# Summing the state outputs of a Mamba block on GpSimd and VectorE instead of TensorE, and moving small evacuations from VectorE to ScalarE

**Trace summary.** One profiled execution on the slowest core, in us unless ns is written; L12 is line 12 of the kernel. 1 busy time (PEld: TensorE's weight loads), 2 busy tenths in 40 slices (PEclk: granted clock), 3 DMA queues, 4 the chain that ended last, 5 costly groups with the idle time before them and its releaser, 6 DMA issues.

```text
span 162.5 us, 2646 instructions; the slowest of 8 cores (160.1 to 162.5 us)
## 1 busy us (share of the span) xinstructions
PE 142.6 (88%) x869; PEld 118.6 (73%) x869; DVE 119.0 (73%) x211; ACT 89.2 (55%) x167; POOL 94.3 (58%) x83
## 2 busy tenths in 40 slices
PE   7998479999879498569999999699999999999980
PEld 5676368565427376457999898588889999999970
DVE  1557799999799599998499899761557566687632
ACT  4249999877969259821521216308436666655510
POOL 1590699999999999920499562735913034230001
PEclk9999857999999959965999999999999999999999
DMA  4790189969299889000000000000000000000101
GB/s 93 213 368 24 27 150 232 83 187 265 91 128 264 200 234 244 24 0 0 0 2 4 0 0 0 0 4 0 0 0 6 0 0 4 0 0 2 36 0 32
DMA packets 11405, 11.84 MB, mean 73 GB/s; under 512 B 1208, under 2 KB 7544, under 8 KB 11392
## 3 DMA queue, kind: packets, MB, share of 16 engines
q1 hardware_dynamic: 11088, 11.57, 29.3%
q10 hardware_dynamic: 304, 0.11, 0.4%
HBM read 11.35 MB, written 0.33 MB: 72 GB/s over the span
## 4 chain that ended last, share of the span: by engine, by line
PE 47%; issue 13%; DMA 11%; DVE 11%; POOL 9%; ACT 4%; SPq 1%; POOLq 1%; DVEq 0%; ACTq 0%
DMA b_rep<-bc_dram 9%; PE ps_m L550 7%; POOL state L1194 7%; PE ps_g L518 4%; PE ps_g L519 4%; PE ps_g L522 4%; PE ps_u L522 4%; PE ps_u L519 4%; PE ps_u L518 4%; DVE state L959 4%; PE ps_y L351 3%; PE ps_y L469 3%; DMA bc_dram<-bc_raw 2%; DVE sg L922 2%; PE ps_m L546 1%
## 5 line engine op out<-in xcount | busy, mean ns | idle before, releaser
L1194 POOL TENSOR_TENSOR state<-u,b_rep 128x512 f32<-128x512 f32 x31 | 39.6, 1305 | 1.4 <-ACT b_rep L736 1.3
L789 ACT ACTIVATE sg<-ps_g 128x512 f32<-128x512 f32 x32 | 19.0, 597 | 36.8 <-PE ps_g L522 35.5
L1056 DVE TENSOR_TENSOR hm<-sg,ps_u 128x512 f32<-128x512 f32 x32 | 21.9, 684 | 20.3 <-PE ps_u L522 12.9
L1219 POOL TENSOR_TENSOR w_lo<-w_stage,w_hi 128x1024 fp32r<-128x1024 f32 x8 | 19.3, 2418 | 14.9 <-ACT w_hi L777 14.9
L518 PE MATMUL ps_g<-x_hi,w_lo 128*128 128x256 f32 x64 | 21.9, 343 | 1.2 <-DVE x_hi L1041 1.2
L1226 POOL TENSOR_TENSOR wd_lo<-w_down,wd_hi 128x512 fp32r<-128x512 f32 x8 | 10.9, 1376 | 18.2 <-ACT wd_hi L783 18.2
L519 PE MATMUL ps_g<-x_hi,w_hi 128*128 128x256 f32 x64 | 18.3, 286 | 0.0
L522 PE MATMUL ps_g<-x_lo,w_hi 128*128 128x256 f32 x64 | 18.3, 286 | 0.0
L522 PE MATMUL ps_u<-x_lo,w_hi 128*128 128x256 f32 x64 | 18.0, 282 | 0.0
L519 PE MATMUL ps_u<-x_hi,w_hi 128*128 128x256 f32 x64 | 18.0, 282 | 0.0
L518 PE MATMUL ps_u<-x_hi,w_lo 128*128 128x256 f32 x64 | 18.0, 281 | 0.0
(11 more groups left out here) (181 smaller groups left out, 356.6 us busy)
## 6 DMA issues: line engine op xcount, KB each, us to landing
b_rep<-bc_dram SPq DMA_DIRECT2D x12, 256.0 KB, 6.4
w_stage<-wg SPq DMA_DIRECT2D x8, 256.0 KB, 4.9
w_stage<-wu SPq DMA_DIRECT2D x8, 256.0 KB, 6.1
w_down<-wd SPq DMA_DIRECT2D x8, 256.0 KB, 6.6
state<-conv_rows SPq DMA_DIRECT2D x1, 512.0 KB, 6.4
w_sb<-w SPq DMA_DIRECT2D x2, 256.0 KB, 7.0
xf<-x SPq DMA_DIRECT2D x2, 128.0 KB, 3.9
win_sb<-win SPq DMA_DIRECT2D x2, 128.0 KB, 4.5
```

The source lines that it names most:

```text
L789: fn(sg[:, p % 2, :], ps_g[p % 2][:, :], ACT.Silu).then_inc(silu_ready, 1)
L1056: tt(hm[:, p % 2, :], sg[:, p % 2, :], ps_u[p % 2][:, :], ALU.mult).then_inc(hm_ready, 1)
L1194: tt(both(state[:, n, :]), both(u[:, c, :]), twice(b_rep[:, q % B_RING, tile(n % 2)]), ALU.mult).then_inc(w_ready, 1)
L1219: tt(w_lo[:, e, :, :], w_stage[:, e % STAGE_RING, :, :], w_hi[:, e, :, :].bitcast(F32), ALU.subtract).then_inc(w_lo_made, 1)
```

**Timings so far.**

| | before |
|---|---|
| device time, median of 3 runs | 164.53 us (163.89 to 164.53) |
| profiled execution | 164.31 us |
| its span, slowest core | 162.5 us (all cores: 160.1 to 162.5) |
| mean granted TensorE clock, that core | 0.947 |
| TensorE busy | 142.6 us (88%) |
| VectorE busy | 119.0 us (73%) |
| ScalarE busy | 89.2 us (55%) |
| POOL busy | 94.3 us (58%) |

**Reference program.**

```python
x = x + mamba(layernorm(x))            # DM=128, d_inner=256, 16 states
x = x + relu(layernorm(x) @ w1.T + b1) @ w2.T + b2
x = layernorm(x0 + x)
# dense sum over 8 experts, FFN 512
acc = sum_e (silu(x @ Wg[e]) * (x @ Wu[e])) @ Wd[e]
out = layernorm(x + acc)

# inside mamba, for each of the 16 states n:
h_n[t] = exp(dt[t] * A_n) * h_n[t-1] + dt[t] * B_n[t] * xc[t]
y[t]   = sum_n C_n[t] * h_n[t] + D * xc[t]
y      = y * silu(z);  return y @ out_proj.T
```

**Patch.** The y of chunk 1 is no longer summed by a tree on POOL and VectorE with four matmuls against the identity into PSUM. POOL adds states 1 to 11 into `state[0]` and 13 and 14 into `state[12]`, one after the other; VectorE adds D * x to the first total, then `state[12]`, then `state[15]`, and gates. ScalarE takes over hT, the relus and the high part of x of chunk 0 from VectorE. The decay of state 15 of chunk 1 goes to the PSUM bank of y, which is now free, and all four tables of places are new.

```diff
-PE_AT = {"spread_c 2": -2.5, "sum_quad 0": 0.25, ..., "sum_quad 1": 6.75, "sum_quad 2": 10.25, "sum_quad 3": 10.75,
-         "out_proj": 11.25, "turn_h": 12.75, ... "turn_x": 15.25, "turn_y": 23.25}
+PE_AT = {"spread_c 2": -2.5, "spread_c 3": 0.75, ... "spread_c 7": 6.75, "out_proj": 11.25, "turn_h": 12.75,
+         ... "turn_x": 15.75, "turn_y": 25.75}
 DVE_AT:
-         "scan 6": -3.6667, "read 4": -3.3333, "read 5": -2.6667, "scan 7": -2.3333, "add_quad 0": -0.75,
-         "scan 8": -0.5, "scan 9": -0.25, "scan 10": 0.5, "read 6": 1.3333, "read 7": 1.6667, "read 8": 2.2,
-         "scan 11": 2.4, "read 9": 2.6, "read 10": 2.8, "scan 12": 3.5, "read 11": 4.3333, "add_quad 1": 4.6667,
-         "read 12": 5.5, "scan 13": 6.2, "scan 14": 6.4, "read 13": 6.6, "add_quad 2": 6.8, "read 14": 7.5,
-         "scan 15": 8.25, "read 15": 8.5, "add_quad 3": 8.75, "gate": 9.5, ...
+         "read 4": -3.6667, "scan 5": -3.3333, "scan 6": -1.6667, "read 5": -1.3333, "scan 7": -0.75, "read 6": -0.5,
+         "scan 8": -0.25, "scan 9": 0.5, "scan 10": 1.3333, "read 7": 1.6667, "read 8": 3.25, "scan 11": 3.5,
+         "read 9": 3.75, "scan 12": 4.5, "scan 13": 5.25, "read 10": 5.5, "read 11": 5.75, "scan 14": 6.1429,
+         "scan 15": 6.2857, "read 12": 6.4286, ... "read 15": 6.8571, "dx": 7.5, "add_late": 9.3333, "gate": 9.6667, ...
 ACT_AT (from -8.72 on the decays of chunk 1 with the work taken over between them):
+         ..., "decay 3": -6.76, "head_h": -6.48, "decay 9": -6.2, "head_relu 0": -5.92, "head_relu 1": -5.64,
+         "head_relu 2": -5.36, "decay 4": -5.08, "head_relu 3": -4.8, "decay 10": -4.52, ... "decay 14": -2.84,
+         "head_x": -2.56, "decay 15": -2.28, "split_hi 5": 3.5, ...
 POOL_AT:
-           "split_lo 2": 1.5, "rsqrt 1 0": 7.25, "split_lo 3": 7.5, "split_lo 4": 7.75, "second 0": 11.3333,
-           "rsqrt 2 0": 11.6667, "first 0": 12.25, "split_lo 5": 12.5, "first 1": 12.75, "first 2": 13.25,
-           "second 1": 13.5, "second 2": 13.75, "first 3": 14.5, "split_lo 6": 15.0714, ...
+           "split_lo 2": 0.5, "rsqrt 1 0": 6.5, "split_lo 3": 7.3333, "split_lo 4": 7.6667, "acc 1": 8.25,
+           "rsqrt 2 0": 8.5, "acc 2": 8.75, "acc 3": 9.3333, "acc 4": 9.6667, "acc 5": 10.3333, "acc 6": 10.6667,
+           "acc 7": 11.5, "acc 8": 12.5, "acc 9": 13.5, "acc 10": 15.0526, "acc 11": 15.1053,
+           "split_lo 5": 15.1579, "acc 13": 15.2105, "acc 14": 15.2632, "split_lo 6": 15.3158, ...
+BANKED = [2, 3, 4, 5, 6, 15]
-    LATE, DA_RING = range(7, NS), NS - 7
+    LATE = range(7, NS - 1)
+    DA_RING = len(LATE)
 TensorE:
-            def sum_quad(r):
-                if r == 0:
-                    pe.wait_ge(scanned, NS + LATE.start)
-                pe.wait_ge(quad_added, r + 1)
-                mm(ps_y[:, :], ident[:, :], state[:, 4 * r, :], start=(r == 0), stop=(r == NR - 1)).then_inc(y_summed, 1)
 ScalarE, exps:
-                elif n == 2:
+                elif n == BANKED[0]:
                     act.wait_ge(y_zeroed, 1)
-                elif n not in LATE:
-                    act.wait_ge(scanned, NS + n)
+                elif n in BANKED:
+                    act.wait_ge(scanned, NS + BANKED[BANKED.index(n) - 1] + 1)
 ScalarE, new:
+            def before_pairs(start, end):
+                for name, numbers in placed(ACT_AT, start, end):
+                    if name == "decay":
+                        exps(1, *numbers)
+                    if name == "split_hi":
+                        split_hi(*numbers)
+                    if name == "head_h":
+                        evac2(0, ps_u[0])
+                    if name == "head_relu":
+                        relu(0, *numbers, (ps_g[1], ps_u[1], ps_m, ps_u[0])[numbers[0]])
+                    if name == "head_x":
+                        split_x(0, ps_g[1])
 VectorE:
-            def add_quad(r):
-                dve.wait_ge(first_added, r + 1)
-                if r == NR - 1:
-                    dve.wait_ge(read_out, TOTAL)
-                    tt(state[:, 4 * r + 2, :], state[:, 4 * r + 2, :], state[:, 4 * r + 3, :], ALU.add).then_inc(second_added[1], 1)
-                    dve.wait_ge(second_added[1], 1)
-                else:
-                    dve.wait_ge(second_added[0], r + 1)
-                tt(state[:, 4 * r, :], state[:, 4 * r, :], state[:, 4 * r + 2, :], ALU.add).then_inc(quad_added, 1)
+            def dx():
+                dve.wait_ge(acc_made, NS - 5)
+                dve.wait_ge(out_done, 1)
+                for t in range(NT):
+                    stt(y2[:, tile(t)], xc[:, 1, tile(t)], col("D", t), state[:, 0, tile(t)], ALU.mult, ALU.add).then_inc(dx_added, 1)
+            def add_late():
+                dve.wait_ge(acc_made, NS - 3)
+                dve.wait_ge(dx_added, NT)
+                tt(y2[:, :], y2[:, :], state[:, NS - 4, :], ALU.add).then_inc(late_added, 1)
+            def gate1():
+                dve.wait_ge(read_out, TOTAL)
+                dve.wait_ge(late_added, 1)
+                tt(y2[:, :], y2[:, :], state[:, NS - 1, :], ALU.add).then_inc(late_added, 1)
+                dve.wait_ge(late_added, 2)
+                dve.wait_ge(sz_ready, NCH)
+                tt(y2[:, :], y2[:, :], sz[:, 1, :], ALU.mult).then_inc(y2_ready, 1)
...
-            evac2(0, ps_u[0])
-            beside(-7, -6)
-            for f, src in enumerate((ps_g[1], ps_u[1], ps_m, ps_u[0])):
-                relu(0, f, src)
-                beside(-6 + 0.5 * f, -5.5 + 0.5 * f)
+            beside(-7, -4)
...
-            high_x(0, ps_g[1])
 POOL:
-            def add(r, first, s):
-                n = 4 * r + first
-                pool.wait_ge(read_out, NS + n + 2)
-                tt(state[:, n, :], state[:, n, :], state[:, n + 1, :], ALU.add).then_inc(s, 1)
+            def acc(k):
+                total = 0 if k < NS - 4 else NS - 4
+                pool.wait_ge(read_out, NS + k + 1)
+                since(pool, acc_made, k - 1 - (k > NS - 4))
+                tt(state[:, total, :], state[:, total, :], state[:, k, :], ALU.add).then_inc(acc_made, 1)
```

More of the change, by code:

```diff
@@ L31 @@
 PACKED = _at
-PE_AT = {"spread_c 2": -2.5, "sum_quad 0": 0.25, "spread_c 3": 1.6667, "spread_c 4": 1.8333, "spread_c 5": 3.25,
[3 rows of a table removed]
-DVE_AT = {"scan 0": -10.5, "scan 1": -9.5, "read 0": -8.6667, "read 1": -8.3333, "scan 2": -7.6667,
[7 rows of a table removed]
[L49 to L52, removed]
@@ L54 @@
-POOL_AT = {"split_lo 2": 1.5, "rsqrt 1 0": 7.25, "split_lo 3": 7.5, "split_lo 4": 7.75, "second 0": 11.3333,
[5 rows of a table removed]
-DECAYS = [list(range(16)), [0, 1, 7, 2, 8, 9, 3, 10, 4, 11, 12, 5, 13, 6, 14, 15]]
+PE_AT = {"spread_c 2": -2.5, "spread_c 3": 0.75, "spread_c 4": 3.6667, "spread_c 5": 3.8333, "spread_c 6": 4.75,
+         "spread_c 7": 6.75, "out_proj": 11.25, "turn_h": 12.75, "ffn1 0": 13.1667, "ffn1 1": 13.3333,
+         "ffn2 0": 13.6, "ffn1 2": 13.7, "ffn2 1": 13.8, "ffn1 3": 13.9, "ffn2 2": 14.1667, "ffn2 3": 14.3333,
+         "turn_x": 15.75, "turn_y": 25.75}
@@ new lines @@
+DVE_AT = {"scan 0": -10.5, "scan 1": -9.5, "scan 2": -8.5, "read 0": -7.6667, "read 1": -7.3333, "scan 3": -6.4,
[7 rows of a table added]
+ACT_AT = {"decay 0": -8.72, "decay 1": -8.44, "decay 7": -8.16, "split_hi 3": -7.88, "split_hi 4": -7.6,
+          "decay 2": -7.32, "decay 8": -7.04, "decay 3": -6.76, "head_h": -6.48, "decay 9": -6.2,
+          "head_relu 0": -5.92, "head_relu 1": -5.64, "head_relu 2": -5.36, "decay 4": -5.08,
+          "head_relu 3": -4.8, "decay 10": -4.52, "decay 11": -4.24, "decay 5": -3.96, "decay 12": -3.68,
+          "decay 13": -3.4, "decay 6": -3.12, "decay 14": -2.84, "head_x": -2.56, "decay 15": -2.28,
+          "split_hi 5": 3.5, "split_down 0": 9.3333, "split_down 1": 9.6667, "split_hi 6": 10.5,
+          "turned_h": 11.25, "split_hi 7": 11.5, "relu 0": 11.75, "split_down 2": 12.25, "relu 1": 12.5,
+          "relu 2": 12.75, "relu 3": 13.3333, "split_down 3": 13.6667, "high_x": 15.5, "split_down 4": 16.5,
+          "take_sum": 17.5, "split_down 5": 18.5, "split_down 6": 20.5, "split_down 7": 27.5}
@@ L64, in placed @@
+POOL_AT = {"split_lo 2": 0.5, "rsqrt 1 0": 6.5, "split_lo 3": 7.3333, "split_lo 4": 7.6667, "acc 1": 8.25,
[6 rows of a table added]
+DECAYS = [list(range(16)), sorted(range(16), key=lambda n: ACT_AT[f"decay {n}"])]
+BANKED = [2, 3, 4, 5, 6, 15]
 def placed(table, start, end):
@@ L85, in build @@
     STAGE_RING, B_RING, B_SPREAD = 3, 4, 3
-    LATE, DA_RING = range(7, NS), NS - 7
+    LATE = range(7, NS - 1)
+    DA_RING = len(LATE)
     NQ = NS // 2
-    NR = NS // 4
     TOTAL = NCH * NS
@@ L221, in build @@
         bc_rows = [sem(f"bc_rows{c}") for c in range(NCH)]
-        w_first, dA_ready, w_ready, scanned, read_out, y_summed, dx_added, first_added, second_added, quad_added = (
+        w_first, dA_ready, w_ready, scanned, read_out, y_summed, dx_added, acc_made, late_added = (
```

(40 more changed lines are left out.)

**Effect.** The kernel now needs 4.9% more time.

| | before | after |
|---|---|---|
| device time, median | 164.21 us (163.52 to 164.53, 4 runs) | 172.94 us (171.31 to 173.05, 4 runs) |
| ratio | | 1.049, 95% interval 1.038 to 1.059 |
| profiled execution | 164.31 us | 172.92 us |
| its span, slowest core | 162.5 us | 171.1 us |
| its cores | 160.1 to 162.5 us | four at 158.1 to 160.1, four at 168.0 to 171.1 us |

The kernel became 4.9% slower. The median hides two groups of cores, so the spans and clocks of all cores come first: the span in us and the mean granted clock of TensorE.

A forecast was written before the change was run, and what follows sets the result against it. TensorE was taken to bound the expert loop and VectorE the stretch before it. Gains not adding, VectorE's 2.8 + 2.0 + about 1.2 = 6.0 us less gave 158.5 us, between 155.5 and 162.5.

The forecast's parts named there:

- Before the loop VectorE decides, and moving 2.8 us off it and the root 1.2 us forward shortens the stretch: Stretch before the expert loop: VectorE, busy 14.77 of 15.25 us, sets when x_hi is ready; gains 2.8 and about 1.2 us.
- By VectorE 6.0 us less up to the output projection: From 56 to 105 us, counted by VectorE's work, the stretch shrinks by 2.8 + 2.0 + about 1.2 = 6.0 us.
- 29 us for VectorE: Expert loop up to the output projection: VectorE has some 29 us of work and may set when gated y is ready.
- POOL's additions only their own length, against POOL's idle time: POOL gets six more additions, 7.4 us at 1.24 us each, against 9.03 us idle while the loop begins.
- TensorE without the sums needs 28 us: Expert loop up to the output projection: TensorE has 28 us of work once the four sum matmuls, 4.3 us, are gone.
- Behind the output projection nothing changes: The part of the kernel after the output projection was expected to stay as it was, with no gain or loss.
- The way to slower that was named: POOL's serial additions end late, holding gated y and scan 15's product; TensorE falls to slow clock: 167 us; slower given 0.08.
- The chance of 0.86 for faster: Whole kernel: probability 0.86 that the change makes it faster, beside 0.06 for the same and 0.08 for slower.

**Why the prediction was wrong.**

The main cause of the measured outcome: the change makes the feed-forward part of chunk 0, just ahead of the expert loop, run densely at full clock on TensorE while VectorE, ScalarE and POOL are all busy, and in each of 10 executions two or more cores were then held: granted at most 0.81 of TensorE's clock from about 60 us to the end. Those cores take 169.5 us on the mean, the others, the undisturbed ones, 158.7 us, and the slowest core is the time: 172.94 us against 164.21 us. With only the first square root of chunk 0's norm put back by one product, so that TensorE again idles 2 to 3.5 us and on 13 of 16 traced cores its clock falls to 1.2 GHz in this part, the changed kernel took 162.4 us, ratio 0.986 (0.983 to 0.989), and on a repeat 162.7 us, ratio 0.989 (0.984 to 0.993), with held cores in 4 of 11 executions. If both had the same share, a split of 10 of 10 against 4 of 11 would come about once in 350 times.

The early root needs the rest of the change beside it. The early square root alone, put into the kernel before, had held cores in 4 of 10 executions, and the rest of the change with the late square root in 4 of 11; both together in 14 of 14, with POOL's additions or without. That hT and the relus on ScalarE are what counts in the rest is argued from TensorE's busy time below; they weren't moved back alone. The kernel before had 9 of 38. With both, but only 8 instead of 24 filler matmuls ahead of this part, it was 4 of 6 on another chip, and in the traced execution, one without held cores, the clock had fallen in this part on five cores of eight. With the early root alone TensorE keeps its clock but is busy only 4.4 of the 6 us from the transpose that opens this part; with ScalarE's relus it is busy all 6.0.

Put by cores: in the three traced executions with held cores all eight cores ran these 6 us without a pause, at 1.00 until the fall; in the five traced ones without held cores at most three cores of eight did. It isn't a rule for the single core: in the first traced execution of the changed kernel cores 2 to 5 did so too and weren't held. And no trace shows a held execution of the kernel before or of those with the early root or the rest of the change alone, so what preceded the fall in their 17 held executions is open. What was shown is this link between the stretch and the held cores, not what in the chip is limited: whether TensorE's own work or that of all engines counts was not tried.

The Trainium skill, "TensorE: Matmul & The Clock Gate", section "Seeing it yourself", describes a peak-current limiter that grants 13/16 of the clock to a whole die once three of its cores run dense matmuls. The level agrees: the held cores are granted 0.81. The rest doesn't. In one execution cores 0, 1, 6 and 7 were held, while cores 2 to 5 on the same two dies were granted 0.97 to 1.00 from 100 to 160 us, and held cores always came in pairs (0 and 1, 2 and 3, 4 and 5, 6 and 7). And the kernel before had no held core in 29 of 38 executions; in the traced one all eight cores were granted 0.98 to 1.00 from 100 to 160 us.

Point by point:

- "Before the loop VectorE decides, and moving 2.8 us off it and the root 1.2 us forward shortens the stretch": right, and more. Over the eight cores x_hi opened the loop at 66.46 us on the mean, after 71.42 us before: 5.0 us earlier, where the prediction had 4.0. The step that failed is the tacit one, that the granted clock stays as the profile of before had it when the work is packed more densely. The last 1.3 us of this gain cost more than all of it: with the root put back the loop still opened 3.7 us earlier (67.75 us), mostly without held cores.
- "By VectorE 6.0 us less up to the output projection": the term that was mis-sized even on undisturbed cores. Over the four of them the projection came at 101.5 us on the mean after 104.0, 2.5 us earlier; with the root put back, on eight undisturbed cores, it was 2.3 us. Core 3, whose rows are used here, gained more than the mean, 3.9 us: 100.55 us after 104.40. From the loop's start to the projection it took 34.9 us where it took 33.3, although four matmuls (4.3 us) were gone. The count was 29 us for VectorE at the durations of before. It was busy 32.26 of the 34 us from 66 to 100 us, since eight scans with the decay in SBUF took 1.77 us instead of 1.32 (3.6 us) and the two halves of D * x 2.5 us instead of 0.9 (1.6 us); as these two are more than the excess, the count itself was 1 to 2 us too high. The prediction gave POOL's additions only their own length, against POOL's idle time. With these 13 additions left out the undisturbed cores were 2.8 us faster, 155.9 us against 158.7. All told, the slowest undisturbed core took 160.3 us on the mean, where it took 162.4 us before: without held cores the change is worth 2.1 us, not 6.0.
- "TensorE without the sums needs 28 us": right, it was busy 28.15 of those 34 us, and idle for the rest, mostly for hm of VectorE. So the matmuls saved were not on the path any more.
- "Behind the output projection nothing changes": true for undisturbed cores (span of core 3 161.9 to 158.1 us, 3.8 less, as much as at the projection), wrong for the held ones: from 100 to 160 us core 1 was busy 58.97 us at 0.81, core 3 52.43 us at 0.99.
- The way to slower that was named (POOL's chain ends late, TensorE waits and falls to 1.2 GHz, 167 us) is not what happened. The projection waited for nothing on any of the eight cores, where it had waited 1.3 us before, and what the held cores lost to the clock they lost mainly at 0.81: their stretch at 0.50, while the loop begins, has a like one in the kernel before (core 0, 72 to 76 us).
- The chance of 0.86 for faster rested on time saved alone; it held no rival in which the saving itself is the trouble.

The slowdown of those scans agrees with the Trainium skill, "SBUF — State Buffer", section "Who interferes with whom": a VectorE instruction with two SBUF inputs contends with a POOL instruction that reads SBUF. The traces bear it out: the scan whose decay is in PSUM took 1.19 us in the same stretch in which those with the decay in SBUF took 1.77. By that, moving a sum from TensorE to POOL is also paid by VectorE, and the move of state 15's decay to PSUM was the right kind of change.

**What to carry to other kernels.**

On all eight cores, look at the granted clock of every core before the time: a median that rises while half of the cores became faster is a clock story, and one number that lets TensorE's clock fall ahead of a dense part can be worth more (here 10 us) than all the work saved. When work goes to POOL, charge VectorE too: count its instructions with both inputs in SBUF and price them at what they take beside a busy POOL, not at their mean of before. A rearrangement that fills idle time should be judged by counting executions as well as by their time, since the cost can come in some of them only (here in 4 of 11 executions of one kernel and in 10 of 10 of another), and by more than one timing, since one and the same kernel had held cores in 6 of 13 executions and then in 1 of 10.

**What the runs showed of the hardware.**

- TensorE's granted clock has a third level besides 1.00 and 0.50: 0.81, taken by pairs of cores and, in every trace that has it, kept to the end of the kernel. Here it costs 10.8 us on a 159 us span (169.5 against 158.7). A held core still falls to 0.50 (core 1 from 70 to 76 us) and comes back to 0.81, not to 1.00.
- The same fillers and nearly the same wait (2.76 and 2.71 us, in one execution) let the clock fall on one core and not on another.
- An addition of two 128x512 f32 tiles takes POOL 1.26 us at best and 2.2 us where a scan of VectorE with its decay in SBUF runs beside it (mean of 13: 1.52 us); beside POOL's work such a scan takes 1.35 to 2.3 us (core 3), one with its decay in PSUM 1.2 us.
